# Decoder layer on eight cores: two mask buffers, new instruction orders on all engines, warm-up matmuls ahead of two transposes dropped

**Profiler page.** The page is one execution under the profiler, slowest core; times in us unless marked ns, Lnnn a source line. Parts: engine busy times, 40 slices in busy tenths (PEclk is TensorE's granted clock), DMA queues, the critical chain, the costliest instruction groups (busy, mean ns, idle before and its releaser), DMA issues.

```text
span 288.6 us, 6423 instructions; the slowest of 8 cores (283.1 to 288.6 us)
## 1 busy us (share of the span) xinstructions
PE 258.0 (89%) x2200; PEld 231.0 (80%) x2200; DVE 173.3 (60%) x569; ACT 201.3 (70%) x758; POOL 90.3 (31%) x83
## 2 busy tenths in 40 slices
PE   8989999998979999999996999899998899979840
PEld 8889898987869897988885898888885787769740
DVE  1676477742441565542975454379768966697965
ACT  3798789575582799948896796698974788823500
POOL 6041231130321234313221451232652556530610
PEclk9999999999995899999999999999999999999995
DMA  7998520001440001343001124300134000000010
GB/s 175 318 327 221 175 84 10 8 33 36 103 125 32 17 5 36 79 107 76 0 6 15 39 79 97 83 2 1 28 93 102 1 37 2 1 2 36 0 39 36
DMA packets 11408, 19.24 MB, mean 67 GB/s; under 512 B 2288, under 2 KB 2800, under 8 KB 11376
## 3 DMA queue, kind: packets, MB, share of 16 engines
q1 hardware_dynamic: 11376, 18.83, 24.2%
HBM read 11.48 MB, written 1.05 MB: 43 GB/s over the span
## 4 chain that ended last, share of the span: by engine, by line
PE 50%; DVE 20%; ACT 15%; issue 8%; DMA 3%; POOL 2%; DVEq 0%; ACTq 0%; POOLq 0%
PE bank_qk L327 12%; PE bank_y L332 7%; PE bank_pt L327 7%; ACT e_sb L630 6%; ACT p_sb L684 6%; PE bank_scores L390 4%; DVE p_sb L882 3%; PE bank_pt L484 3%; PE bank_hc L401 3%; PE bank_qk L351 3%; DVE mem L921 2%; PE bank_scores L475 2%; DMA mask_sb<-in_mask 2%; PE bank_qk L460 2%; PE bank_pv L501 2%
## 5 line engine op out<-in xcount | busy, mean ns | idle before, releaser
L684 ACT ACTIVATE p_sb<-p_sb,negmax 128x128 f32<-128x128 f32 x128 | 49.9, 394 | 8.7 <-DVE negmax L882 8.4
L1002 POOL TENSOR_TENSOR p_sb<-p_sb,rsum 128x512 f32<-128x512 f32 x32 | 34.4, 1078 | 68.3 <-DVE rsum L889 68.3
L630 ACT ACTIVATE e_sb<-bank_scores,negmax 128x128 f32<-128x128 f32 x128 | 45.0, 386 | 3.2 <-DVE negmax L819 2.2
L882 DVE CUSTOM_DVE_ANT_0 p_sb<-bank_scores,tbias 128x128 f32<-128x128 f32 x128 | 29.4, 286 | 20.1 <-PE bank_pt L484 16.9
L979 POOL TENSOR_TENSOR vn<-v_sb,rsum 128x512 f32<-128x512 f32 x16 | 16.7, 1043 | 61.4 <-DVE rsum L825 54.4
L630 ACT ACTIVATION_READ_ACCUMULATOR e_sb<-bank_scores,negmax 128x1 f32 x128 | 29.0, 226 | 0.0
L1010 POOL TENSOR_TENSOR h_lo<-h_sb,h_hi 128x512 fp32r<-128x512 f32 x16 | 22.1, 1387 | 21.2 <-DVE h_sb L910 8.9
L819 DVE TENSOR_REDUCE negmax<-bank_scores 128x8 f32<-128x1024 f32 x16 | 19.5, 1220 | 8.4 <-PE bank_scores L390 8.1
L684 ACT ACTIVATION_READ_ACCUMULATOR p_sb<-p_sb,negmax 128x1 f32 x128 | 24.5, 191 | 0.0
L691 ACT COPY pT<-bank_pt 128x512 f32<-128x512 f32 x28 | 16.5, 588 | 10.1 <-PE bank_pt L484 10.0
L332 PE MATMUL bank_y<-wpj_hi,h_lo 128*128 128x256 f32 x64 | 19.1, 299 | 2.7 <-POOL h_lo L1010 2.2
(11 more groups left out here) (160 smaller groups left out, 741.3 us busy)
## 6 DMA issues: line engine op xcount, KB each, us to landing
q_stack<-q_hi SPq DMA_DIRECT2D x32, 64.0 KB, 2.0
k_stack<-kz_hi SPq DMA_DIRECT2D x32, 64.0 KB, 2.0
pT<-in_weights SPq DMA_DIRECT2D x5, 256.0 KB, 5.3
r_sb<-in_weights SPq DMA_DIRECT2D x5, 256.0 KB, 9.5
c_raw<-in_cT SPq DMA_DIRECT2D x4, 256.0 KB, 3.0
h_sb<-in_weights SPq DMA_DIRECT2D x4, 256.0 KB, 9.9
x<-in_weights SPq DMA_DIRECT2D x4, 256.0 KB, 10.1
x_res<-in_x SPq DMA_DIRECT2D x4, 256.0 KB, 2.7
```

The source lines that it names most:

```text
L630: last = act.activation(e_sb[:, s, hh, b, :], SS[:, hh, s * T + b * P:s * T + (b + 1) * P], ACT.Exp, bias=negmax1[:, hh, s, b:b + 1], accu ...
L684: last = act.activation(p_sb[:, j % 2, h, :], p_sb[:, j % 2, h, :], ACT.Exp, scale=-1.0, bias=negmax2[:, j % 2, h:h + 1], accum_out=sums2[ ...
L882: last = dve.tensor_tensor_reduce(p_sb[:, j % 2, h, :], SS[:, j % 2, h * P:(h + 1) * P], tbias[:, g % 2, b, :], -1.0, LARGEST, ALU.add, AL ...
L1002: pool.tensor_tensor(p_sb[:, j % 2, :, :], p_sb[:, j % 2, :, :], rsum2[:, j % 2, :].unsqueeze(2).to_broadcast([P, REP, P]), ALU.mult)\
```

**Starting point.**

| | us |
|---|---|
| median of 3 runs (lowest, highest) | 289.0 (287.48, 290.75) |
| the profiled execution | 290.48 |
| its span, core 2, the slowest | 288.6 |
| spans of the eight cores | 283.6, 285.3, 288.6, 286.4, 283.1, 285.6, 284.7, 285.3 |
| their mean granted clocks | 0.987, 0.973, 0.967, 0.976, 0.987, 0.975, 0.987, 0.974 |
| TensorE busy, core 2 | 258.0 (89%) |
| ScalarE, VectorE, GpSimd busy, core 2 | 201.3, 173.3, 90.3 |

**Computes.**

```python
def layer(x, ctx, side, mask):                      # x, ctx: (64, 128, 256)
    # self attention, H = 16, P = 64
    q, k, v = (einsum('bsd,hpd->bhsp', x, w) + b for w, b in qkv)
    attn = softmax(einsum('bhqp,bhkp->bhqk', q, k) / 8, axis=2)
    a = einsum('bhqk,bhkp->bqhp', attn, v).reshape(64, 128, 1024) @ l_w.T + l_b
    x = layernorm(x + a)
    # cross attention, 16 heads of 16, keys and values of 4 heads, from ctx
    scores = q2 @ k2.T * 0.25
    ct = cumsum(side, axis=1)
    scores += tbw * log1p(abs(ct[:, :, None] - ct[:, None, :])) + (1 - mask) * -1e9
    x = layernorm(x + (softmax(scores, axis=-1) @ v2) @ Wo)
    # feed-forward 256 -> 1024 -> 256, five steps of a leaky unit, share of spikes
    y = square(relu(x @ W_fc.T)) @ W_proj.T
    return layernorm(x + spikes(y) / 5)
```

**Patch.** The tile of the mask gets two buffers with a semaphore each, so the load of the mask of group g waits for the time bias of group g - 2 instead of g - 1. The eight warm-up matmuls ahead of the x2 transposes of groups 2 and 3 are dropped; those at the start stay. The lists of SyncE, TensorE, ScalarE, VectorE and GpSimd are in a new order with the same pieces. On SyncE the stacked keys of group 0 go ahead of its stacked queries, and the context of group 1 ahead of both.

```diff
@@ -46,7 +46,7 @@
 assert PAIRS == UNITS == FT == 2 * STEPS and VU == STEPS and DC == G == 2 and KV * REP * XD == D
 
 X2_BUFS = 3
-WARM_UP, WARM_GAP = 12, 8
+WARM_UP = 12
 X_COLS, QKB_COLS = DC * T, 2 * PAIRS
 ROWS = 2 * XD
...
@@ -153,7 +153,7 @@
         k_stack, q_stack = sb("k_stack", [KV, 2, T], F32R), sb("q_stack", [KV, DC, T], F32R)
         vpad = sb("vpad", [2, G, KV, 3 * XD])
         row_time = sb("row_time", [G])
-        mask_sb = sb("mask_sb", [G, P])
+        mask_sb = sb("mask_sb", [2, G, P])
         tbias = sb("tbias", [2, G, P])
         x1T = sb("x1T", [DC, T])
...
@@ -177,7 +177,7 @@
         vb_loaded, consts_loaded, side_loaded = sem("vb_loaded"), sem("consts_loaded"), sem("side_loaded")
         w_hi, w_split, consts_set, qb_set = sem("w_hi"), sem("w_split"), sem("consts_set"), sem("qb_set")
         x_loaded, xr_loaded, c_loaded = sem("x_loaded"), sem("xr_loaded"), sem("c_loaded")
-        mk_loaded, out_stored = sem("mk_loaded"), sem("out_stored")
+        mk_loaded, out_stored = [sem(f"mk_loaded{i}") for i in range(2)], sem("out_stored")
         xh_ready, xl_ready, xr_ready = sem("xh_ready"), sem("xl_ready"), sem("xr_ready")
         qk_mm, qk_evac = sem("qk_mm"), sem("qk_evac")
...
@@ -253,8 +253,8 @@
                 sp.dma_start(RAW[SLOT[i]], weights[i]).then_inc(raw_loaded[SLOT[i]], 16)
 
             def mask_in(g):
-                sp.wait_ge(tb_ready, past(g))
-                sp.dma_start(mask_sb[:, :, :], mask[g].partition_broadcast(P)).then_inc(mk_loaded, 16)
+                sp.wait_ge(tb_ready, past(g - 1))
+                sp.dma_start(mask_sb[:, g % 2], mask[g].partition_broadcast(P)).then_inc(mk_loaded[g % 2], 16)
 
             def context_in(g):
...
@@ -308,11 +308,11 @@
                 for r in (jp, 2 + jp):
                     stack_rows(q_stack[:, r], r, q2_lo, q2_hi, (0, 1, 1), q_stacked[jp])
 
-            piece(15); piece(16); piece(17); piece(18); piece(19); piece(20); piece(21); piece(22); piece(23)
-            x_parts_in(2); mask_in(1); residual_in(1); queries_stacked(0, 0); keys_stacked(0); queries_stacked(0, 1)
-            context_in(1); x_parts_in(3); mask_in(2); residual_in(2); queries_stacked(1, 0); queries_stacked(1, 1)
-            context_in(2); keys_stacked(1); mask_in(3); residual_in(3); context_in(3); keys_stacked(2)
-            queries_stacked(2, 0); queries_stacked(2, 1); keys_stacked(3); queries_stacked(3, 0)
+            mask_in(1); piece(15); piece(16); piece(17); piece(18); piece(19); piece(20); piece(21); piece(22)
+            piece(23); x_parts_in(2); mask_in(2); context_in(1); keys_stacked(0); residual_in(1)
+            queries_stacked(0, 0); queries_stacked(0, 1); x_parts_in(3); mask_in(3); residual_in(2); context_in(2)
+            keys_stacked(1); queries_stacked(1, 0); queries_stacked(1, 1); residual_in(3); context_in(3)
+            keys_stacked(2); queries_stacked(2, 0); queries_stacked(2, 1); keys_stacked(3); queries_stacked(3, 0)
             queries_stacked(3, 1); result_out(0); result_out(1); result_out(2); result_out(3)
 
...
@@ -513,8 +513,6 @@
 
 
             def x2_transposed(g):
-                if g >= GROUPS - 2:
-                    keep_warm(WARM_GAP)
                 pe.wait_ge(x2_ready, g + 1)
                 transposed(PV, x2[:, g % X2_BUFS]).then_inc(x2t_mm, 1)
 
@@ -552,40 +550,39 @@
             keep_warm(WARM_UP)
 
             qk_proj(0); qk_proj(1); v_proj(0); scores_self(0); qk_proj(2); qk_proj(3); v_proj(1); qk_proj(4)
-            scores_self(1); qk_proj(5); v_proj(2); context_self(0); qk_proj(6); qk_proj(7); attn_out(0)
-            scores_self(2); context_self(1); v_proj(3); attn_out(1); values_and_times(0); scores_self(3)
-            context_self(2); qk_proj(8); qk_proj(9); attn_out(2); v_proj(4); scores_self(4); context_self(3)
-            qk_proj(10); qk_proj(11); attn_out(3); qk_proj(12); qk_proj(13); scores_self(5); context_self(4)
-            v_proj(5); x1_transposed(0); qk_proj(14); scores_self(6); qk_proj(15); queries(0); attn_out(4); keys(0)
-            context_self(5); v_proj(6); scores_self(7); v_proj(7); context_self(6); attn_out(5); qk_proj(16)
-            qk_proj(17); scores_x(0); scores_x(1); v_proj(8); scores_x(2); context_self(7); values_and_times(1)
-            weights_T(0); scores_x(3); attn_out(6); weights_T(1); scores_x(4); v_proj(9); weighted_values(0)
-            weights_T(2); qk_proj(18); scores_self(8); weights_T(3); attn_out(7); qk_proj(19); qk_proj(20)
-            scores_x(5); weights_T(4); context_self(8); scores_self(9); x1_transposed(1); qk_proj(21); queries(1)
-            weighted_values(1); scores_x(6); scores_x(7); attn_out(8); weights_T(5); qk_proj(22); scores_self(10)
-            context_self(9); qk_proj(23); keys(1); heads_out(0, 0); attn_out(9); scores_self(11); v_proj(10)
-            weighted_values(2); weights_T(6); v_proj(11); weights_T(7); context_self(10); weighted_values(3)
-            qk_proj(24); qk_proj(25); scores_x(8); scores_x(9); v_proj(12); scores_x(10); scores_x(11)
-            heads_out(0, 1); v_proj(13); weights_T(8); context_self(11); attn_out(10); weights_T(9)
-            values_and_times(2); scores_self(12); weights_T(10); attn_out(11); qk_proj(26); x2_transposed(0)
-            scores_x(12); scores_x(13); v_proj(14); weights_T(11); context_self(12); qk_proj(27); qk_proj(28)
-            scores_self(13); weighted_values(4); weighted_values(5); weights_T(12); keys(2); x1_transposed(2)
-            ffn_up(0); scores_x(14); scores_x(15); attn_out(12); weights_T(13); heads_out(1, 0); queries(2)
-            qk_proj(29); context_self(13); qk_proj(30); scores_self(14); qk_proj(31); v_proj(15); weighted_values(6)
-            attn_out(13); scores_x(16); scores_x(17); weights_T(14); context_self(14); weights_T(15)
-            values_and_times(3); scores_self(15); weighted_values(7); weights_T(16); heads_out(1, 1); attn_out(14)
-            ffn_down(0); scores_x(18); weights_T(17); context_self(15); keys(3); scores_x(19); scores_x(20)
-            attn_out(15); scores_x(21); ffn_up(1); weights_T(18); x2_transposed(1); ffn_up(2); weights_T(19)
-            scores_x(22); ffn_up(3); x1_transposed(3); scores_x(23); ffn_down(1); weighted_values(8); weights_T(20)
-            queries(3); weighted_values(9); weights_T(21); ffn_down(2); ffn_down(3); ffn_up(4); weights_T(22)
-            heads_out(2, 0); weights_T(23); weighted_values(10); scores_x(24); weighted_values(11); scores_x(25)
-            ffn_up(5); heads_out(2, 1); ffn_up(6); scores_x(26); scores_x(27); ffn_down(4); weights_T(24); ffn_up(7)
-            weights_T(25); scores_x(28); x2_transposed(2); ffn_down(5); scores_x(29); weights_T(26); ffn_down(6)
-            weights_T(27); ffn_up(8); weights_T(28); weighted_values(12); weighted_values(13); scores_x(30)
-            scores_x(31); ffn_up(9); weights_T(29); ffn_up(10); heads_out(3, 0); ffn_down(7); weights_T(30)
-            weighted_values(14); weights_T(31); ffn_up(11); weighted_values(15); heads_out(3, 1); ffn_down(8)
-            ffn_down(9); ffn_down(10); x2_transposed(3); ffn_down(11); ffn_up(12); ffn_up(13); ffn_up(14); ffn_up(15)
-            ffn_down(12); ffn_down(13); ffn_down(14); ffn_down(15)
+            scores_self(1); context_self(0); qk_proj(5); v_proj(2); attn_out(0); qk_proj(6); scores_self(2)
+            context_self(1); qk_proj(7); v_proj(3); attn_out(1); values_and_times(0); scores_self(3); context_self(2)
+            qk_proj(8); qk_proj(9); attn_out(2); v_proj(4); scores_self(4); context_self(3); qk_proj(10); qk_proj(11)
+            v_proj(5); attn_out(3); keys(0); scores_self(5); context_self(4); qk_proj(12); x1_transposed(0)
+            qk_proj(13); queries(0); attn_out(4); scores_self(6); qk_proj(14); context_self(5); v_proj(6); qk_proj(15)
+            v_proj(7); scores_self(7); context_self(6); attn_out(5); qk_proj(16); qk_proj(17); scores_x(0)
+            scores_x(1); attn_out(6); values_and_times(1); scores_x(2); scores_x(3); context_self(7); weights_T(0)
+            v_proj(8); weights_T(1); attn_out(7); scores_self(8); qk_proj(18); qk_proj(19); weighted_values(0)
+            v_proj(9); x1_transposed(1); scores_x(4); scores_x(5); weights_T(2); keys(1); weights_T(3)
+            context_self(8); scores_self(9); qk_proj(20); weighted_values(1); attn_out(8); qk_proj(21); scores_x(6)
+            scores_x(7); heads_out(0, 0); queries(1); context_self(9); weights_T(4); qk_proj(22); weights_T(5)
+            attn_out(9); scores_self(10); weighted_values(2); weights_T(6); v_proj(10); qk_proj(23); v_proj(11)
+            scores_self(11); weights_T(7); context_self(10); v_proj(12); attn_out(10); v_proj(13); weighted_values(3)
+            context_self(11); scores_x(8); scores_x(9); heads_out(0, 1); qk_proj(24); qk_proj(25); values_and_times(2)
+            scores_x(10); attn_out(11); weights_T(8); x2_transposed(0); scores_x(11); qk_proj(26); weights_T(9)
```

(97 more changed lines are left out.)

81 lines of the change are left out of this document (9 added, 72 removed).

**Forecast.** The prediction took TensorE to bound the kernel where the orders change. Its sum was 289.0 - 3.5 (stage at 80 us) - 2.5 (warm-ups) + 1.5 (new waits) = 284.5 us, with a range of 279.5 to 290.0 us.

**Outcome.** Faster: a run takes 3.2% less time than it did.

The kernel after takes 279.29 us (median of 4 runs, 279.23 to 280.12), the kernel before 288.59 us beside it (287.48 to 290.75). The ratio is 0.968, with a 95% interval of 0.962 to 0.974. Medians here are over all executions of a kernel, ratios over the undisturbed ones only: in some executions a die runs at a lower granted clock and some per cent longer.

What follows compares the result with a forecast made beforehand.

Steps and rivals of the forecast that it cites:

- TensorE is the bound: Where the orders change, TensorE is busy for 89% of the span; only idle time, clock and dropped matmuls can return.
- The stage at 80 us: Largest recoverable item: the wait ahead of scores_x(2) and the slow stretch, 3 to 4 us on the slowest core.
- the wait of 1.9 us: TensorE waits 1.88 us ahead of scores_x(2) at 85.47 us, for the second half of the stacked queries; expected to go.
- the half clock behind it: Core 2's clock of 0.74 in the stage at 80 us, put at about 2.6 us of lost work.
- The half clock goes with the wait: In the stage at 80 us, the slow stretch was expected to go with the wait more often than not.
- The prediction's strongest way to the other side: Fresh mid-span wait of about 2 us, half clock on most cores, low-clock final FFN: 292 us; slower by over 1%: 0.12.
- The warm-ups give 2.5 us: Dropped ahead of x2 transposes, 1.95 us each: the one at 231.69 us worth 1 to 2 us, the last at most 1.
- 1.5 us charged for new waits: Since the orders are new everywhere, 1.5 us was added to the time for new waits.
- The second mask buffer removes waits on the DMA queue only: The mask's second buffer was said to remove only DMA queue waits; it got no term in the sum.
- Nothing is gained from 260 us on: The end is a chain of h_lo, squares, spikes and norms whose order hardly changes, so no gain there.

Runs made afterwards that it cites:

- the last two kernels: Kernel after with scores_x(23) moved behind x1_transposed(3): 281.13 us, ratio 0.961; kernel after with the eight warm-up matmuls put back: 282.47 us, ratio 0.967.

**Why the prediction was wrong.**

The main cause of the measured outcome: the new orders took TensorE's idle time between 60 and 180 us from 7.4 us to 0.4 us, and the new lists behind that were what let the kernel keep the lead. The kernel fell from 288.59 to 279.29 us. With the new order up to 182 us and the old one behind it, the idle time between 60 and 180 us was the same 0.4 us, and yet the kernel came to 0.993 of the time before, because TensorE then waited: it was idle for 13.9 us between 180 and 255 us instead of 8.5 us. With the old order ahead and the new one behind it, three feed-forward pieces were bunched where the two meet, and the kernel was 2.0% slower than before. So the gain was not had from the early half alone; what the late half gives alone stays open.

Point by point:

1. **TensorE is the bound, and an order can only return idle time, clock and dropped matmuls.** Right. On core 4 of each kernel, one of the least disturbed (283.1 us before, 275.0 us after), the sum comes near: 7.0 us less idle time from 60 to 180 us, 1.9 us more from 180 to 255 us, 1.4 us more at the start and behind 255 us, 3.9 us of warm-ups gone, together 7.6 of 8.1 us.

2. **The stage at 80 us gives 3 to 4 us: the wait of 1.9 us and the half clock behind it.** This is the step that failed, as a term of the sum that was mis-sized, and twice. First, the wait was one among many. It went, because the operands of the piece that waited were made earlier: keys above all, at 53.7 us, so that the 24 issues of 0.6 us each ended 8 us ahead of their reader. The prediction gave as reason only that more work follows the queries. But the stage rows of the kernel before, 112.63 us busy in the 120 us from 60 to 180 us, show 7.4 us that an order could return, and all but 0.4 us came back. The prediction priced the longest single wait and never took the sum of the stage. Second, the half clock was priced at half its cost. A mean clock of 0.74 over 20 us is 0.26 of 20 us of full-clock time lost, 5.2 us, and not 2.6 us: core 2 ran at half clock from 85.5 to 95.7 us. That is nearly all of the gap of 5.5 us between the slowest and the fastest core, of which the prediction left the greater part unexplained. Core 2 starts scores_x(2) 0.35 us ahead of core 4, and scores_x(18) 5.2 us behind it (193.4 and 188.2 us).

3. **The half clock goes with the wait.** Half right. It went from the stage at 80 us on all cores, and it came back at 195.8 to 198.4 us on all eight, among or right behind waits of 1.29, 1.00 and 1.1 to 1.6 us. Before, it lasted 10.2 us on one core, 6.8 us on four and was absent on three; after, 6.8 us on six and 3.4 us on two. In the mean of the cores that is 2.3 us of full-clock time lost before and 3.0 us after, so the clock gave nothing back. What did change is that the cores agree better: before, the others ended up to 5.5 us behind the fastest; after, the slowest core is 2.8 us behind it. That took about 2 us off the slowest core, which is the time. The prediction's strongest way to the other side, a fresh wait in mid-span that brings half clock on most cores, thus did happen, and was priced at 292 us. It cost 1.7 or 3.4 us a core, and the idle time that came back was more; the second half of it, a low clock in the last feed-forward steps, came on two cores only, for 3.4 us at 259 us, if one leaves out the last 7 to 9 us, which every core of both kernels ends at half clock. The Trainium skill, "TensorE: Matmul & The Clock Gate" (Part 1), has the clock set by how busy TensorE has been; the rows agree in that the falls at 85 and 198 us stand among or behind idle stretches. Core 0 before shows that an idle stretch does not always bring it: 0.20 us busy from 84 to 86 us, and the clock stayed at 1.00.

4. **The warm-ups give 2.5 us.** Wrong where it was argued. Dropped from the kernel before alone, they gave nothing (ratio 1.000, 0.996 to 1.004): TensorE then waited 0.67 and 0.80 us ahead of the transposes and up to 1.71 us for h_lo, and five cores got a stretch of half clock between 215 and 255 us. That a stretch is busy did not make it the bound. In the new order they were worth about 1.5 us by the trace: from scores_x(18), the piece at 182 us, to the end it is 93.6 us without and 95.0 us with them in the mean of the cores. There the split is as the prediction had it, most of it at the first transpose and little at the last, where TensorE waits 1.6 us without them. Their effect on the time is not resolved, since the two ratios, 0.968 and 0.967, are the same within their intervals.

5. **1.5 us charged for new waits.** Right in kind and sign, and too small as a number for behind 180 us (3.1 us more idle from there to the end). With point 2 the orders were put at 2 us net, and they gave 6 to 7 us: of the 8.1 us on core 4, 1.5 us are the warm-ups.

6. **The second mask buffer removes waits on the DMA queue only.** Not tested alone. SyncE's new list with the two buffers, under the old compute lists, cost 5.6%: a residual load behind the stacked keys held GpSimd for 28.28 us and TensorE for 14.76 us. So the transfers' order is no gain by itself. That it fits the new compute order, in which keys(0) runs 14 us earlier, is argued and was not run: no kernel had the new compute lists with the old list of SyncE. The program shows that the buffer is more than a wait saved: VectorE's new list has mask_bias(1) ahead of time_bias(0), and with one buffer the load of the second mask would wait for that time bias while VectorE waits for the load, so the new order could not run. This was read from the lists.

7. **Nothing is gained from 260 us on.** Right, and a little was lost there: from the first transpose of x2_transposed(3) to the end it is 26.7 us before and 27.9 us after (core 4 of each). It is 28.0 us in the kernel before with only the warm-ups dropped (core 1), so the loss goes with the warm-ups and not with the order.

What stays open: which pieces of the late order carry its 5 us. One of them was isolated: with scores_x(23) behind x1_transposed(3), the stacks of the keys of the last group began at 200.22 us instead of 195.20 us and scores_x(24) waited 1.0 to 2.7 us, which cost about 0.5 us by the trace and could not be seen in the time. The waits of 1.83 us for VectorE and 2.24 us for GpSimd that the old late order showed were not taken apart. The kernel after was not run again beside the last two kernels, nor were the lists of the engines changed one at a time.

**What to carry to other kernels.**

- Where one engine is the bound and only the order changes, take the idle time of that engine over each whole stage as the most that an order can return (here 7.4 us in 120 us), and not the longest wait in it (1.9 us). A stretch at a mean clock of 0.74 has lost 0.26 of its length, not half of that.
- A lead won in the middle lasts only if the next resource down the line lets it through; ask what the first piece of the last group waits for (here 24 transfers that take 0.6 us each to issue, released by the last reader of the group ahead), and whether that moves too.
- Filler matmuls in an engine that is 90% busy can still be free (3.9 us of them here, in the old order) and cost 1.5 us in another order: look at what follows them, and what would end the wait if they were gone.

**What the runs showed of the hardware.**

- Issuing is a cost of its own: SyncE took 0.51 to 0.62 us for most of its 64 KB stack transfers, which landed 2.0 us after their issue began, so that 24 of them kept it for 16 us. With only SyncE's order and the mask buffers changed, that queue held up TensorE by way of GpSimd for 14.76 us.
- The half clock (0.50, which is 1.2 GHz) began at 195.8 to 198.4 us on all eight cores, among or right behind waits of 1.0 to 1.6 us each. A single wait of 1.80 to 1.89 us at 85 us, which all eight cores of the kernel before had, brought it on five of them (0.74 in the stage on core 2, 1.00 on core 4). From scores_x(2) to scores_x(18) core 2, with 10.2 us of it, took 5.6 us longer than core 4, which had none; the four cores with 6.8 us took 2.3 to 2.6 us longer.
- The kernel before took 288.59 and 289.5 us in two groups of runs and 291.62 us on another chip, 0.7% to 1% above the others, which is more than the smaller effects here. Stretches measured within one trace, from one named piece to the end, told those apart where the times could not; between the two chips most of the difference lay ahead of 56 us (1.1 and 1.5 us in the same code).
